# Second-layer attention and its neighbours in a two-layer transformer kernel: products with the low part ordered last, turned probabilities in other PSUM banks, and a result stored in two column halves by two queues

## Chip, cores and metric

One Trainium2 chip, 8 cores, all of which run the same program on their own part of the data. Cores 0 to 3 form one die, cores 4 to 7 the other. The time of a run is the device time of the slowest core, in microseconds (us).

## What is computed

The reference is two transformer layers with residuals and layer norms before and after each block, in float32, on x of 2 x 512 x 512:

```python
x = x + _layernorm(_L0_attn_ref(_layernorm(x), qkvw, qkvb, ow, ob))      # 32 heads of 16
x = x + _layernorm(_L0_ffn_ref(_layernorm(x), w_gate, w_up, w_down))     # octonion, ternary weights, silu(gate) * up
x = x + _layernorm(_L1_attn_ref(_layernorm(x), Wq, ..., Wo))             # causal, 32 heads of 128, 8 key groups, latent k and v
x = x + _layernorm(_L1_ffn_ref(_layernorm(x), W_base, ..., cores))       # base product + low-rank experts weighted by a router
```

## The kernel before

**Precision.** A float32 product is made of three products of rounded halves: each operand has a high part (fp32r copy) and a low part (the remainder). `three` (L285) issues high x high, high x low, low x high for each chunk of the contraction, in that order, into one PSUM bank. The high part of an operand that comes out of PSUM is copied by ScalarE, the remainder is subtracted by VectorE behind it. For weights that come by DMA, ScalarE copies and GpSimd (or VectorE in the first projections) subtracts.

**Stages.** A core holds one batch of 512 tokens. Stage one (`heads_and_attention0`, L318): layer norm, four blocks of transposes (L736), projections of the heads (`project_heads`, L582) and values, attention 0 with SP and ScalarE copying stacks of heads within SBUF (`load_head`, L309). In its head PE also issues matmuls whose results nobody reads (`keep_busy`, L704: 10, 5 and 7 of 512 columns). The last signals `busy_done`, for which the first loads of heads wait. Stage two (`middle`, L1106): output norm, then the feed-forward block in four steps of 128 tokens (`step`, L1262; `gate_up`, L1234), and the latents of the second attention. Stage three (`layer1`, L1471): the second attention for the core's own 128 queries, and the last feed-forward block.

**Second attention.** PE's order is written out at L1784 to L1806. For each of eight groups g of four heads: scores(g), queries(g+1), weigh(g-1) (probabilities times values), keys_of(g+1), turn_queries(g+1), outputs(g-1), turn(g) (ten transposes of the probabilities). Group 0 has its last values in the place of outputs; group 6 has no outputs; in group 7 outputs(5) come. After the loop: half of outputs(6), weigh(7), the other half, outputs(7). The banks: scores 0 to 2, keys 3 (K_BANK), turned queries 4 (QT_BANK), outputs 5, queries 6 (Q_BANK), context 7 (C_BANK). The turned probabilities go to banks 3, 4 and 7 (in the last group 6 instead of 7), so turn(g) waits (L1729 to L1731) for the low keys and low queries of group g+1, which free banks 3 and 4.

ScalarE's order in a group (L1918 to L1939): exponents, high part of query weights, query rows, high context (`context`), high keys, high queries, high turned probabilities, high output weights (`high_o`, L1861). VectorE: masks, maxima, normalise, low context, low keys, low queries, low turned probabilities. GpSimd: low query weights, low output weights. SP loads the output weights of group g into the single buffer `wo_raw` after GpSimd has subtracted those of group g-1 (`load_o`, L1614), and right behind it the query weights of group g+3.

**Tail.** Layer norms on VectorE with the power on GpSimd; PE bridges the first with 23 `keep_busy` matmuls (L1813), transposes, issues 6 more, and multiplies with the router's weights (L1821) when the low part is there, then with the base weights. VectorE normalises and adds, SP stores 128 x 512 outputs by one DMA (L1643).

## Time and profile before

| | us |
|---|---|
| median of 2 runs | 403.24 (402.76 to 403.72) |
| profiled execution | 400.63 |
| its span, slowest core (core 7) | 398.9 |
| spans of the 8 cores | 392.5 to 398.9 |
| PE busy on core 7 | 371.0 |

The profile is of one execution. The page shows the slowest core; any core's rows can be asked for. Times in the timelines are us from the core's first instruction. A row of a timeline merges neighbouring instructions of one kind, with its start, its length, and in brackets the idle time of the engine before it and who ended that. PEclk is the granted clock of PE as a share of 2.4 GHz. In the view by windows, the clock is shown as 1.00 before its first recorded change.

### The profile page before, as it was taken

The page shows a single profiled execution, that of the slowest core. Times are in us where ns is not written, and L with a number is a line of the kernel's source. Part 1 is how long each engine was busy: PE and PEld are TensorE (multiplying, and loading weights), DVE is VectorE, ACT ScalarE, POOL GpSimd, SP SyncE. Part 2 cuts the span into 40 slices and gives each one's busy share as a digit, 9 for nine tenths or more (in the row PEclk, how much of TensorE's full clock was granted, in tenths as well). Part 3 has the DMA queues.
Part 4 walks back from the last instruction along what each step waited for, and adds up shares of the span by engine and source line. Part 5 has one row for each costly group of instructions (what it writes and reads, how often), then busy time and mean ns, then how long its engine had stood idle before and what let it go on. Part 6 is the DMA issues. An engine that isn't in the chain of part 4 may idle for free.

```text
span 398.9 us, 6028 instructions; the slowest of 8 cores (392.5 to 398.9 us)
## 1 busy us (share of the span) xinstructions
PE 371.0 (93%) x2170; PEld 262.5 (66%) x2170; DVE 264.0 (66%) x519; ACT 210.9 (53%) x376; POOL 184.8 (46%) x259
## 2 busy tenths in 40 slices
PE   4999899999999899989999999999999999979892
PEld 3786564444444345778878789777878888768671
DVE  3967987998999841645858554546855866578242
ACT  1641124878888785243443132586766875677200
POOL 3492429555593620105253401075368765876410
PEclk9899996999999989999999999999999999999997
DMA  7976331244340300901100205415053245431000
GB/s 195 323 193 105 56 61 22 43 71 71 67 80 2 108 28 2 313 4 49 58 0 2 105 0 210 150 30 182 1 211 125 107 191 210 141 116 63 0 0 26
DMA packets 13757, 37.13 MB, mean 93 GB/s; under 512 B 3052, under 2 KB 3196, under 8 KB 11424
## 3 DMA queue, kind: packets, MB, share of 16 engines
q1 hardware_dynamic: 13440, 36.35, 31.0%
q10 hardware_dynamic: 288, 0.39, 0.6%
q8 instruction: 17, 0.28, 0.3%
q14 instruction: 12, 0.10, 0.1%
HBM read 30.05 MB, written 0.26 MB: 76 GB/s over the span
## 4 chain that ended last, share of the span: by engine, by line
PE 64%; DVE 13%; ACT 8%; DMA 6%; issue 4%; POOL 3%; SPq 1%; POOLq 0%; ACTq 0%
PE psum L289 19%; PE psum L1243 10%; PE psum L670 9%; PE psum L655 8%; PE psum L1257 6%; DMA ctx<-in_wo 4%; PE psum L634 3%; POOL spare L1649 2%; DVE small L893 2%; DVE m_down L1956 2%; ACT psum L1877 2%; DVE m_up L1956 2%; ACT spare L1871 1%; PE psum L1250 1%; ACT qk L1841 1%
## 5 line engine op out<-in xcount | busy, mean ns | idle before, releaser
L899 DVE TENSOR_REDUCE small<-psum 128x1 f32<-128x512 f32 x100 | 62.3, 682 | 6.6 <-PE psum L634 6.6
L1181 POOL TENSOR_TENSOR ln_rstd<-ln_eps,neghalf 128x1 f32<-128x1 f32 x16 | 8.8, 551 | 82.5 <-DVE ln_eps L1370 82.5
L1649 POOL TENSOR_TENSOR spare<-ctx,spare 128x2048 fp32r<-128x2048 f32 x6 | 27.7, 4623 | 26.8 <-ACT spare L1871 26.8
L1649 POOL TENSOR_TENSOR qk<-ternary,qk 128x2048 fp32r<-128x2048 f32 x8 | 36.8, 4599 | 3.9 <-ACT qk L1841 3.9
L1013 ACT ACTIVATE x_res<-psum 128x512 f32<-128x512 f32 (+1 forms) x56 | 33.5, 661 | 9.3 <-PE psum L655 9.3
L1013 ACT ACTIVATE wkv_raw<-psum 128x512 f32<-128x512 f32 (+1 forms) x58 | 33.0, 635 | 5.7 <-PE psum L655 5.4
L1956 DVE TENSOR_TENSOR m_up<-psum,m_gate 128x512 fp32r<-128x512 f32 (+1 forms) x32 | 18.3, 620 | 24.1 <-ACT m_gate L1883 17.7
L289 PE MATMUL psum<-spare,m_down 128*128 128x512 f32 x120 | 30.5, 401 | 2.2 <-DVE m_down L1956 1.4
L289 PEld LDWEIGHTS psum<-spare,m_down 128*128 128x128 f32 x120 | 21.9, 188 | 9.4 <-DVE m_down L1956 3.4
L1956 DVE TENSOR_TENSOR m_down<-psum,m_down 128x512 fp32r<-128x512 f32 (+1 forms) x24 | 16.3, 690 | 17.5 <-ACT m_down L1859 13.5
L1257 PE MATMUL psum<-m_down,qk 128*128 128x512 f32 x96 | 24.3, 402 | 0.1
L1313 ACT ACTIVATE ternary<-psum,tern_scales 128x512 f32<-128x512 f32 (+1 forms) x12 | 7.7, 640 | 27.4 <-PE psum L1243 27.4
L1883 ACT ACTIVATE m_gate<-psum 128x512 fp32r<-128x512 f32 (+1 forms) x24 | 10.9, 527 | 19.5 <-PE psum L1736 19.5
L289 PE MATMUL psum<-qk,xT_hi 128*128 128x512 f32 x64 | 20.2, 397 | 0.0
L1257 PEld LDWEIGHTS psum<-m_down,qk 128*128 128x128 f32 x96 | 17.4, 188 | 4.3 <-issue 0.5
L1243 PE MATMUL psum<-m_gate,tT_hi 128*128 128x512 f32 (+1 forms) x48 | 18.3, 381 | 1.5 <-DVE tT_lo L1396 1.5
L893 DVE TENSOR_REDUCE small<-psum 128x2 f32<-128x1024 f32 x14 | 16.7, 1218 | 4.1 <-PE psum L634 4.1
L1982 DVE TENSOR_SCALAR x_res<-psum,small 128x512 f32<-128x512 f32 (+3 forms) x32 | 17.6, 551 | 1.1
L1243 PE MATMUL psum<-m_up,tT_lo 128*128 128x512 f32 (+1 forms) x48 | 17.9, 373 | 0.0
L1243 PE MATMUL psum<-m_gate,tT_lo 128*128 128x512 f32 (+1 forms) x48 | 17.9, 373 | 0.0
L1243 PE MATMUL psum<-m_up,tT_hi 128*128 128x512 f32 (+1 forms) x48 | 17.8, 372 | 0.0
L1877 ACT ACTIVATE psum<-psum,small 128x512 f32<-128x512 f32 (+3 forms) x32 | 15.9, 497 | 3.4 <-DVE small L1974 3.4
(256 smaller groups left out, 1021.6 us busy)
## 6 DMA issues: line engine op xcount, KB each, us to landing
ternary<-in_wq SPq DMA_DIRECT2D x7, 1024.0 KB, 8.4
ctx<-in_wo SPq DMA_DIRECT2D x7, 1024.0 KB, 6.4
m_up<-qk SPq DMA_DIRECT2D x30, 64.0 KB, 2.3
spare<-qk SPq DMA_DIRECT2D x24, 64.0 KB, 2.4
v<-in_x SPq DMA_DIRECT2D x2, 512.0 KB, 6.0
ctx<-in_qkvw SPq DMA_DIRECT2D x1, 1024.0 KB, 9.6
wkv_raw<-in_qkvw SPq DMA_DIRECT2D x1, 1024.0 KB, 12.5
x_res<-in_qkvw SPq DMA_DIRECT2D x1, 1024.0 KB, 15.6
```

What stands on the lines that cost most here:

```text
L289: mm = pe.matmul(dst, s, m, start=(start and n == 0), stop=(stop and n == len(steps) - 1))
L655: pe.matmul(bank[again_bank(n, h)], stack[rows, K_SIDE, q * P:(q + 1) * P], stack[rows, Q_SIDE, :], start=True, stop=True).then_inc(rescor ...
L670: mm = pe.matmul(bank[6][h * VW:(h + 1) * VW, of], vst[t % VBUFS][:, q, h, :], pT[n % 2][:, h, of], start=(q == 0 and half == 0), stop=(q ...
L893: dve.tensor_reduce(negmax[t % 2][:, q, 2 * pair:2 * pair + 2], psum[:, 2 * pair:2 * pair + 2, :], AX_X, ALU.max, negate=True).then_inc(ma ...
L899: dve.tensor_reduce(negmax[t % 2][:, q, h:h + 1], bank[first_bank(n, j)], AX_X, ALU.max, negate=True).then_inc(maxed, 1)
L1013: act.activation(pT[n % 2][:, heads, :], psum[:, at:at + width, :], ACT.Exp).then_inc(exped, width)
L1243: mm = pe.matmul(dst, s[:, c, :], mats[c], start=(n == 0), stop=(n == 2 * KC - 1))
L1257: mm = pe.matmul(bank[1][:, :], s[:, n, :], m_down[:, n, :], start=(n == 0 and s is hT_hi), stop=(n == NHC - 1 and s is hT_lo))
L1649: pool.tensor_tensor(flat(lo), flat(raw), flat(hi).bitcast(F32), ALU.subtract).then_inc(sem.sem, 1)
L1877: act.activation(bank[bk][:, at:at + (q + 1) * P], bank[bk][:, at:at + (q + 1) * P], ACT.Exp, bias=negmax[:, q:q + 1], accum_out=den[:, q: ...
L1956: dve.tensor_tensor(dst, src, hi.bitcast(F32), ALU.subtract).then_inc(sem.sem, 1)
L1982: dve.tensor_scalar(probs[:, PROB_AT[q]:PROB_AT[q] + (q + 1) * P], bank[bk][:, at:at + (q + 1) * P], rden[:, q:q + 1], None, ALU.mult).the ...
```

## The change

- A new helper `three_by_part` issues one kind of product over all chunks before the next. Head 0 of the first projections is made of high x high and high x low in its first half, once the high weights are there, and of low x high in its second, which waits for the low weights.
- The fillers of the first stage go from 10, 5 and 7 to one; those ahead of the router's products from 6 to 4.
- In the first step of the feed-forward block, the high x products of gate and up come first and wait only for the high part of x; the low ones follow.
- The turned probabilities go to banks 6, 7 and 3 (in the last group 6, 4 and 3), and turn(g) waits at its start only for the normalised probabilities and for the query rows of group g+1; ahead of the second tile for the low context, ahead of the third for the low keys. queries(g) get a wait for the first turned tile of group g-2.
- weigh puts the products with the low probabilities last; the last group's waits for these only ahead of them. outputs are split into a high part, which waits for the high context, and a low part, which waits for the low. After the loop the high part of outputs(6), eight products, comes before weigh(7), and the low part, four, behind it.
- The router's products are split in the same way.
- The last normalisation and addition are made in two halves of 256 columns. SP stores the first half and ScalarE the second.

```diff
@@ -290,6 +290,16 @@
...
 
+def three_by_part(pe, dst, chunks, parts, start=True, stop=True):
+
+    for n, (s_hi, s_lo, m_hi, m_lo) in enumerate(chunks):
+        for i, x in enumerate(parts):
+            s, m = ((s_hi, m_hi), (s_hi, m_lo), (s_lo, m_hi))[x]
+            mm = pe.matmul(dst, s, m, start=(start and n == 0 and i == 0),
+                           stop=(stop and n == len(chunks) - 1 and i == len(parts) - 1))
+    return mm
+
+
 Q_SIDE, K_SIDE = 0, 1
...
@@ -583,7 +593,8 @@
...
             if half == 0:
-                pe.wait_ge(wk_lo_ok if n == K else wq_lo_ok, chunk + 1)
+                if m:
+                    pe.wait_ge(wk_lo_ok if n == K else wq_lo_ok, chunk + 1)
                 if m == 4:
...
@@ -592,6 +603,15 @@
...
                     pe.wait_ge(out_lo, 5)
+            if m == 0:
+                pairs = [(w_hi[n][:, c, cols], w_lo[n][:, c, cols], xT_hi[:, c, :], xT_lo[:, c, :]) for c in range(KC)]
+                if half == 0:
+                    pe.wait_ge(w_hi_ok, 1)
+                    three_by_part(pe, bank[HEAD_BANKS[m]], pairs, (0, 1), stop=False)
+                else:
+                    pe.wait_ge(wk_lo_ok if n == K else wq_lo_ok, chunk + 1)
+                    three_by_part(pe, bank[HEAD_BANKS[m]], pairs, (2,), start=False).then_inc(proj, 1)
+                return
             chunks = range(half * KC // 2, (half + 1) * KC // 2)
...
@@ -726,7 +746,6 @@
...
         pe.wait_ge(ones_ok, 1)
-        keep_busy(10)
         pe.wait_ge(ident_ok, 1)
...
@@ -735,9 +754,7 @@
...
             mm.then_inc(turned, 1)
-            if t == 1:
-                keep_busy(5)
-        keep_busy(7).then_inc(busy_done, 1)
+        keep_busy(1).then_inc(busy_done, 1)
         pe.wait_ge(xT_lo_ok, QT)
...
@@ -1231,6 +1248,16 @@
...
 
+        def gate_up_opening():
+            pairs = (m_gate, bank[2]), (m_up, bank[5])
+            for s, sem in ((tT_hi, tT_hi_ok), (tT_lo, tT_lo_ok)):
+                pe.wait_ge(sem, 1)
+                for m, b in pairs:
+                    for c in range(KC):
+                        mm = pe.matmul(b[:, :], s[:, c, :], m[:, c, 0:HI, 0:MAIN], start=(s is tT_hi and c == 0),
+                                       stop=(s is tT_lo and c == KC - 1))
+            mm.then_inc(gu_done, 1)
+
         def gate_up(t, g, first):
...
@@ -1260,8 +1287,11 @@
...
         def step(t, first, last):
-            pe.wait_ge(tT_lo_ok, t + 1)
-            gate_up(t, 0, first)
+            if first:
+                gate_up_opening()
+            else:
+                pe.wait_ge(tT_lo_ok, t + 1)
+                gate_up(t, 0, first)
             if first:
...
@@ -1548,13 +1578,17 @@
...
 
+    def TURN_BANK(g):
+
+        return QT_BANK if g == HK - 1 else C_BANK
+
     def turns(g):
 
-        return (3, ((0, 0),)), (4, ((1, 0), (3, 3 * P))), (6 if g == HK - 1 else 7, ((2, 0),))
+        return (Q_BANK, ((0, 0),)), (TURN_BANK(g), ((1, 0), (3, 3 * P))), (K_BANK, ((2, 0),))
 
...
 
-        return (3, 0, 0, 4 * P), (4, 0, 4 * P, 4 * P), (6 if g == HK - 1 else 7, 0, 8 * P, 2 * P)
+        return (Q_BANK, 0, 0, 4 * P), (TURN_BANK(g), 0, 4 * P, 4 * P), (K_BANK, 0, 8 * P, 2 * P)
 
...
@@ -1640,8 +1674,8 @@
...
         sp.wait_ge(*x4_ok.at(1))
-        sp.dma_start(out, x_res[:, 0, :]).then_inc(stored.sem, 16)
-        sp.wait_ge(*stored.at(16))
+        sp.dma_start(out[:, 0:D // 2], x_res[:, 0, 0:D // 2]).then_inc(stored.sem, 16)
+        sp.wait_ge(*stored.at(32))
 
...
@@ -1678,6 +1712,8 @@
...
                 pe.wait_ge(bridge.wq0_lo_ok, KC)
+            if g >= 2:
+                pe.wait_ge(*pT_lo_ok.at(3 * (g - 2) + 1))
             hi, lo = wq_hi[g % 2], wq_lo[g % 2]
...
@@ -1727,9 +1763,13 @@
...
             pe.wait_ge(*normed.at(QT * (g + 1)))
-            pe.wait_ge(*k_lo_ok.at(min(g + 2, HK)))
-            pe.wait_ge(*q_lo_ok.at(min(g + 2, HK)))
+            if g + 1 < HK:
+                pe.wait_ge(*q_rows_ok.at(g + 2))
             for bk, tiles in turns(g):
+                if bk == C_BANK and g:
+                    pe.wait_ge(*c_lo_ok.at(g))
+                if bk == K_BANK:
+                    pe.wait_ge(*k_lo_ok.at(min(g + 2, HK)))
                 for t, at in tiles:
...
@@ -1738,23 +1778,35 @@
...
         def weigh(g):
-            pe.wait_ge(*pT_lo_ok.at(3 * (g + 1)))
+            pe.wait_ge(*(pT_hi_ok if g == HK - 1 else pT_lo_ok).at(3 * (g + 1)))
+            if g == HK - 1:
+                pe.wait_ge(*c_lo_ok.at(g))
             hh, hl, lh = (v_hi, pT_hi), (v_hi, pT_lo), (v_lo, pT_hi)
-            passes = [(0, hh)] + [(t, x) for t in range(1, QT) for x in (hh, hl, lh)] + [(0, hl), (0, lh)]
+            passes = [(t, x) for x in (hh, lh) for t in range(QT)] + [(t, hl) for t in (1, 2, 3, 0)]
             for n, (t, (v, p)) in enumerate(passes):
+                if n == 2 * QT and g == HK - 1:
+                    pe.wait_ge(*pT_lo_ok.at(3 * (g + 1)))
                 mm = pe.matmul(bank[C_BANK][:, t * P:S], v[:, t, g * D1:(g + 1) * D1],
...
 
-        def outputs(g, heads=range(REP)):
+        def output_chunks(g):
+            return [(cT_hi[:, h, :], cT_lo[:, h, :], wo_his[g][:, h, :], wo_los[g][:, h, :]) for h in range(REP)]
+
+        def outputs_high(g):
+            pe.wait_ge(*c_ok.at(g + 1))
+            pe.wait_ge(*wo_lo_ok.at(O_SPLIT.index(g) + 1))
+            three_by_part(pe, bank[O_BANK][:, :], output_chunks(g), (0, 1), start=(g == 0), stop=False)
+
+        def outputs_low(g):
             pe.wait_ge(*c_lo_ok.at(g + 1))
-            pe.wait_ge(*wo_lo_ok.at(O_SPLIT.index(g) + 1))
-            last = REP - 1 in heads
-            mm = three(pe, bank[O_BANK][:, :], [(cT_hi[:, h, :], cT_lo[:, h, :], wo_his[g][:, h, :], wo_los[g][:, h, :])
-                                                for h in heads], start=(g == 0 and 0 in heads), stop=(g == HK - 1 and last))
-            if last:
-                mm.then_inc(o_done.sem, 1)
+            three_by_part(pe, bank[O_BANK][:, :], output_chunks(g), (2,), start=False, stop=(g == HK - 1)
+                          ).then_inc(o_done.sem, 1)
+
+        def outputs(g):
+            outputs_high(g)
+            outputs_low(g)
 
...
@@ -1800,9 +1852,9 @@
...
             turn(g)
-        outputs(HK - 2, range(REP // 2))
+        outputs_high(HK - 2)
         weigh(HK - 1)
-        outputs(HK - 2, range(REP // 2, REP))
+        outputs_low(HK - 2)
         outputs(HK - 1)
...
@@ -1815,11 +1867,13 @@
...
         mm.then_inc(x_turned.sem, 1)
-        keep_busy(6)
+        keep_busy(4)
+        small_chunks = [(tT_hi[:, c, :], tT_lo[:, c, :], ar_hi[:, c, :], ar_lo[:, c, :]) for c in range(KC)]
+        pe.wait_ge(*tT_hi_ok.at(1))
+        pe.wait_ge(*ar_lo_ok.at(1))
+        three_by_part(pe, bank[2][:, 0:NS], small_chunks, (0, 1), stop=False)
         pe.wait_ge(*tT_lo_ok.at(1))
-        pe.wait_ge(*ar_lo_ok.at(1))
-        three(pe, bank[2][:, 0:NS], [(tT_hi[:, c, :], tT_lo[:, c, :], ar_hi[:, c, :], ar_lo[:, c, :])
-                                     for c in range(KC)]).then_inc(small_done.sem, 1)
+        three_by_part(pe, bank[2][:, 0:NS], small_chunks, (2,), start=False).then_inc(small_done.sem, 1)
         pe.wait_ge(*wb_lo_ok.at(1))
...
@@ -1949,6 +2003,8 @@
...
         act.activation(zT, bank[3][:, 0:P], ACT.Copy).then_inc(zT_ok.sem, 1)
+        act.wait_ge(*x4_ok.at(2))
+        act.dma_start(out[:, D // 2:], x_res[:, 0, D // 2:]).then_inc(stored.sem, 16)
 
...
@@ -2048,9 +2104,11 @@
...
         statistics(2, y[:, :])
-        apply(2, y[:, :], y[:, :]).then_inc(applied.sem, 1)
-        dve.wait_ge(*applied.at(3))
-        dve.tensor_tensor(x_own, x_own, y[:, :], ALU.add).then_inc(x4_ok.sem, 1)
+        for half in range(2):
+            of = slice(half * D // 2, (half + 1) * D // 2)
+            apply(2, y[:, of], y[:, of]).then_inc(applied.sem, 1)
+            dve.wait_ge(*applied.at(3 + half))
+            dve.tensor_tensor(x_own[:, of], x_own[:, of], y[:, of], ALU.add).then_inc(x4_ok.sem, 1)
 
```

## Rows read from the trace of the kernel before

**Rows 1.** The page, busy us, share of the span, instructions of each engine: PE's part.

```profile
PE 371.0 (93%) x2170; PEld 262.5 (66%) x2170; DVE 264.0 (66%) x519; ACT 210.9 (53%) x376; POOL 184.8 (46%) x259
```

**Rows 2.** The list of cores: span and mean granted clock.

```profile
core 0: 392.8 us, clock 0.995
core 7: 398.9 us, clock 0.978
```

**Rows 3.** Chain of waits, core 7, head and first step: start, us, what.

```profile
15.13 0.69 DVE xT_lo L819
...
169.88 0.70 DVE tT_lo L1396
```

**Rows 4.** Timeline of PE, core 7, head.

```profile
9.35 1.94 PE L736 MATMUL psum<-ident,ternary 128*128 128x128 f32 x8 [2.77 <-DVE ternary L814]
...
13.81 0.66 PE L736 MATMUL psum<-ident,ternary 128*128 128x128 f32 x4 [0.35 <-DVE ternary L814]
14.22 1.86 PE L707 MATMUL psum<-spare 128*128 128x512 f32 x7
16.57 0.47 PE L289 MATMUL psum<-xT_hi,wkv_hi 128*128 128x512 f32 x1 [0.49 <-DVE m_down L946]
```

**Rows 5.** Timeline of PE, core 7, later: the idle times.

```profile
170.72 0.48 PE L1243 MATMUL psum<-m_gate,tT_hi 128*128 128x512 f32 x1 [1.50 <-DVE tT_lo L1396]
...
281.04 1.28 PE L1736 MATMUL psum<-ident,x_res 128*128 128x128 f32 x10 [0.28 <-DVE tT_lo L1956]
...
294.59 1.25 PE L1736 MATMUL psum<-ident,x_res 128*128 128x128 f32 x10
...
304.61 3.06 PE L289 MATMUL psum<-spare,m_down 128*128 128x512 f32 x12 [0.29 <-DVE m_down L1956]
307.50 0.71 PE L1736 MATMUL psum<-ident,x_res 128*128 128x128 f32 x5
...
358.65 1.28 PE L1736 MATMUL psum<-ident,x_res 128*128 128x128 f32 x10 [1.84 <-DVE tT_lo L1956]
...
374.68 1.67 PE L289 MATMUL psum<-qk,m_down 128*128 128x512 f32 x6 [1.48 <-DVE m_down L1956]
```

**Rows 6.** Timelines of SP, ScalarE and GpSimd, core 7, group 4's output weights.

```profile
328.93 0.33 SPq L1617 DMA_DIRECT2D ctx<-in_wo  x1
...
336.11 1.92 ACT L1871 ACTIVATE spare<-ctx 128x2048 fp32r<-128x2048 f32 x1 [0.81 <-DMA ctx<-in_wo]
...
338.11 4.62 POOL L1649 TENSOR_TENSOR spare<-ctx,spare 128x2048 fp32r<-128x2048 f32 x1 [4.63 <-ACT spare L1871]
```

**Rows 7.** Timeline of ScalarE and DMA issues (us to landing), core 0, 318 to 331 us.

```profile
330.18 1.93 ACT L1871 ACTIVATE spare<-ctx 128x2048 fp32r<-128x2048 f32 x1
...
ctx<-in_wo SPq DMA_DIRECT2D x1, 1024.0 KB, 4.8
```

**Rows 8.** Busy by window, core 7, head: the engines, then PEclk, DMA share, GB/s.

```profile
9.00:10.00 1.00, 0.65 (x3) 0.69 (x4) 1.00 (x3) 0.00 (x0) 0.00 (x0) 0.50 0.94 334
...
13.00:14.00 1.00, 0.65 (x7) 0.41 (x5) 0.75 (x2) 1.00 (x2) 0.00 (x0) 1.00 0.98 365
```

**Rows 9.** Timeline of PE, core 2, head: ten fillers.

```profile
2.67 4.63 PE L707 MATMUL psum<-spare 128*128 128x512 f32 x10 [2.67 <-POOL spare L306]
```

**Rows 10.** Busy by window, core 3.

```profile
62.00:63.00 1.00, 0.87 (x3) 0.29 (x2) 1.00 (x3) 0.31 (x2) 1.00 (x3) 0.76 0.00 0
...
72.00:73.00 1.00, 1.00 (x10) 0.25 (x12) 0.69 (x1) 0.60 (x1) 1.00 (x3) 0.62 0.01 4
```

**Rows 11.** Timelines of VectorE and PE, core 7, ahead of the router's products.

```profile
384.80 0.69 DVE L1956 TENSOR_TENSOR tT_lo<-psum,tT_hi 128x512 fp32r<-128x512 f32 x1 [1.38 <-ACT tT_hi L1946]
...
385.55 0.39 PE L289 MATMUL psum<-m_down,tT_hi 128*128 128x24 f32 x2
```

**Rows 12.** Timeline of VectorE and DMA issues (us to landing), core 7, last stage.

```profile
394.18 0.69 DVE L2053 TENSOR_TENSOR x_res<-x_res 128x512 f32<-128x512 f32 x1
...
out<-x_res SPq DMA_DIRECT2D x1, 256.0 KB, 2.1
```


## Prediction

> **What bounds the kernel now.** I read the page first. Core 7, the slowest, has a span of 398.9 us; the execution took 400.63 us, 2.6 us under the median of 403.24 us. So every sum below is made inside that execution, and its difference is then set on 403.24 us. The page also shows how full TensorE (PE) is: 371.0 us, 93% [rows 1]. Little can be won except where PE stands idle, or in the head and tail, where it waits for short chains of other engines. The list of cores comes next: they end between 392.8 and 398.9 us with one and the same program, and the later core is the one with the lower granted clock [rows 2]. The clock has to be watched.
>
> The chain of waits then gives the head. It goes through the last split of x (VectorE, ends 15.82 [rows 3]), 24 products on PE, and the loads of the first heads. A shift of the first products therefore shifts the rest. PE's timeline shows the starts themselves: the first product of the first head starts at 16.57, after seven fillers and a wait for the low half of the weights [rows 4]. Later the same view has the idle times that the change is aimed at: 1.50 us ahead of the first gate product, 0.29 us in an ordinary group of the second attention, 1.84 us ahead of the turning in group 6, 1.48 us ahead of the last output product [rows 5]. The timelines of SP, ScalarE and GpSimd show a second cycle under the attention, that of the output weights [rows 6, 7].
>
> **Head, products with a remainder last.** Head 0 no longer waits for the low weights: it can start about 0.05 us after 15.82 instead of at 16.57. Gain 0.7 us. Its eight first products take 1.9 us or more and outlast the 0.7 us by which the low weights are late, so no wait is put in the place of the old one. The first heads' loads on SP and ScalarE still wait for the fillers' semaphore, now given before the products start, and still for the low queries and keys after 24 products: these set them.
>
> **Head, fillers.** 21 of 22 fillers go. They compute nothing, and removing their own time gains nothing: the seven end (16.08) before 16.57. But they keep PE's clock up. On core 7 PE rested before 9.35; the granted clock was 0.50 (1.2 GHz of 2.4) at 9 to 10 us, and was back at 1.00 by 13, after transposes and fillers without a pause [rows 4, 8]. Without fillers PE has only sixteen transposes and one filler before 15.9, with gaps between. I expect the projections to begin at 1.2 GHz. Price of that: the ten fillers on core 2 took 4.63 us, about 0.44 us from start to start; the seven at full clock took 1.86 us, about 0.235 us [rows 4, 9]. So t us at the low clock lose t x (1 - 0.235/0.44) = 0.47 t. For t the trace gives 3.1 us as the shortest (9.35 to about 12.4 on core 7) and about 10 us as the longest (core 3, from about 62.5 to 72.6) [rows 8, 10]. Since the projections are dense, as the work from 9.35 was, I take 4.5 us, nearer to the short one: 2.1 us lost. Four transposes cost 0.66 us at the full clock and half of 1.94 us at the low one [rows 4], 0.3 us more on the path to 15.82. The head in all: +2.1 + 0.3 - 0.7 = +1.7 us; bounds +1.05 (t = 3.1) and +4.3 (t = 10), and -0.7 if the clock never falls.
>
> The Trainium skill, "TensorE: Matmul & The Clock Gate", Part 1, says that the throttled clock is the default and that activity lifts it; Part 4 adds that transposes do not count as such activity in the same way. The trace agrees with the first (0.50 behind a rest). By the second my stretch begins with the projections, which is what I took; if the transposes counted fully, the third rival below would hold.
>
> **First gate and up products.** The 1.50 us wait covers ScalarE's copy and VectorE's subtraction. The eight products with the high half now start when the copy is done and the subtraction begins, at 169.88, instead of 170.72 [rows 3, 5]; about 0.09 us of issue stays, so 0.75 us is gained. The eight take 8 x 0.235 = 1.9 us and cover the 0.70 us subtraction. Bounds 0.6 and 0.85 us.
>
> **Attention, groups 0 to 6.** The order of the three turned tiles now is banks 6, 7, 3, so that turning waits no longer for the next group's low queries and keys at its start; outputs start on the high context. In an ordinary group this removes the 0.29 us. PE would then need 12.62 us a group instead of 12.91 (294.59 to 307.50) [rows 5]. Here the second cycle matters. The output weights have one raw buffer: SP loads, ScalarE splits (1.92 us), GpSimd subtracts (4.62 us), and only then SP loads again. On core 7 the load issued at 328.93 landed at about 336.1, 7.2 us, and ScalarE waited 0.81 us for it [rows 6]. One turn is 7.2 + 1.9 + 4.6 + 0.1 = 13.8 us, more than 12.62. ScalarE does that split ahead of the exponentials, so its wait is handed on. On core 7, then, the gaps removed on PE are no gain: what stays is the 0.28 us that turning in group 0 loses to the same wait (281.04), and about 0.2 us of slack in the cycle, 0.5 us together. On core 0 a load takes 4.8 us, a turn is 11.4 us and the split follows its predecessor without a wait [rows 7]. There the whole is gained: 0.28, about 0.6 in group 1, 4 x 0.29 = 1.2, and in group 6 1.84 less what scores still wait for, about 0.7; together 2.7 us. I take core 7's 0.5, since it is the slowest core that makes the time. The new waits inside the turning, for the low context and the low keys ahead of its second and third tile, are over in an ordinary group, because the outputs come in between; in group 6 they lie behind the first four transposes and before scores, whose own wait for the low queries is later still. The new wait of queries(g) for the first turned tile: that tile is out of its bank about 2 us after turning begins, while scores, queued between, end 3 us after it. It costs nothing; should it wait all the same, the bound is the 1.25 us of the turning in each group [rows 5].
>
> **Attention, end.** weigh(7) has eight passes that need no low probabilities, and the last output product no longer waits for VectorE's 0.70 us behind the copy: of the 1.48 us idle 0.7 goes. About 0.3 us more comes from the earlier copy of context 6. Sum 1.0 us; bounds 0.7 and 1.5.
>
> **Router products.** They start behind the ScalarE copy, whose end lets the subtraction begin at 384.80, instead of behind the subtraction, at 385.55 [rows 11]: 0.7 us. Two fillers less, 2 x 0.235 us, let PE be free at about 384.8. The eight high products of 24 columns last until the subtraction is done. Bounds 0.4 and 0.8.
>
> **Output.** Apply and add become four operations of half the width; the add takes 0.69 us, the apply not more [rows 12]. Half the time each would add nothing, the full time each up to 1.4 us; I take 0.2 us. The second half's DMA has half of 256 KB, and the store took 2.1 us from issue to landing; I take 0.1 us off that. Net +0.1 us, bounds -0.4 and +1.4. Beside it, the Trainium skill ("DMA: Bandwidth & Descriptors", "Issuing engines are not separate DMA queues"): transfers started by several engines run on the same 16 DMA engines, and only issue time is saved. By that rule the second queue saves at most the 0.35 us of one issue; I count none of it, as the last half is issued by ScalarE alone.
>
> **Sum.** +1.7 - 0.75 - 0.5 - 1.0 - 0.7 + 0.1 = -1.15 us: 399.5 us in the profiled execution's terms, 402.1 us against the median.
>
> **Rivals.**
> - The loads of output weights stay hidden on the core that ends last, as on core 0: attention gains 2.7 instead of 0.5, 399.9 us. For it: the loads of core 0 [rows 7]; against it: the wait on core 7, which is the slowest. 20%.
> - Slower: the low clock holds longer at the start of the projections. The rest gains 2.85 us, the head costs 0.47 t - 0.4, so it decides from t = 6.9 us on. With the 10 us of core 3: +4.3 - 2.85 = +1.45, 404.7 us. For it: that stretch occurred with PE mostly at work; against it: the projections are denser. 20%.
> - The clock is not lost in the head, so its fillers were idle weight: -0.7 instead of +1.7, in all -3.55, 399.7 us. For it: core 0 shows no fall there in its mean of 0.995; against it: it had the fillers. 12%.
> - My forecast, 402.1 us: 45%, its own range 401.0 to 403.0. The remaining 3% are for something that I don't see.
>
> **How the numbers follow.** The range reaches from below the two faster rivals (399.9 and 399.7, with half a microsecond for the bounds of the smaller terms) to just under the slower one at its full length: 399.2 to 404.4 us leaves out about 2 in 10. A measurement of this kernel can tell about 2%, 8 us, from no change, and all four cases lie within that: faster by over 2% has a chance of 2%, within 2% 96%, slower by over 2% 2%.
>
> **What would show each step.** In the changed kernel's profile: the first head's product starts near 16.0 to 16.2, the granted clock is 0.50 there, and is 1.00 again by about 20.5; the wait ahead of the first gate product is about 0.75 us; the idle 0.29 us ahead of the outputs is gone; a slow core has ScalarE waiting for the output weights in groups 2 to 6, each turn of loads 13 us or more; the last output product starts about 0.8 us after its predecessor's end; the router products start right behind the copy. The forecast is wrong if the clock is at 1.00 at 17 us, if it is still at 0.50 at 23 us, or if the slowest core has 12.6 us between its load issues.

## The result and the profile after

| | before | after |
|---|---|---|
| median | 402.67 us (399.28 to 404.44, 10 runs) | 397.7 us (394.91 to 399.45, 11 runs) |
| ratio, 95% interval | 1 | 0.988 (0.984 to 0.992) |
| profiled execution | 400.63 us | 396.03 us |
| spans of the 8 cores | 392.5 to 398.9 us | 389.2 to 394.2 us |

The kernel became 1.2% faster, 5.0 us; the prediction was 402.1 us, 1.1 us faster than the 403.24 us shown, with a range that ended at 399.2. So it was wrong. By the bound of 2% the change still counts as "the same", as predicted. Times and ratios here and below leave out executions in which the cores of one die had a lower clock and took some per cent longer; only the profile of the kernel with the attention's part alone is of such an execution.

The page of the changed kernel (its slowest core is now core 2), busy time by engine, answers to [rows 1]:

```profile
PE 365.7 (93%) x2147; PEld 258.2 (66%) x2147; DVE 262.8 (67%) x521; ACT 210.5 (53%) x376; POOL 184.7 (47%) x259
```

PE has 23 instructions fewer (21 fillers of the head, two of the tail) and is still busy for 93% of a shorter span. The list of cores, answering to [rows 2]:

```profile
core 0: 393.0 us, clock 0.981
core 1: 389.3 us, clock 0.985
core 2: 394.2 us, clock 0.983
...
core 6: 389.2 us, clock 0.985
```

Before, spans followed the clock. Now cores 1 and 2 have almost the same clock and lie 4.9 us apart. Most of what separates them is found in the second attention.

To see where the time went I read on every core of both traces when the same landmarks start, and took means over the 8 cores. All are starts of rows, of VectorE for the first and of PE's matmuls for the others: the last split of x (`xT_lo`), the first scores of the first attention, the turned maxima, the first and the last turning of x around the feed-forward block, the first transpose of the probabilities of group 0 and the last of group 7 in the second attention, the tail's fillers, the first product of the last pair in the tail (`zT`), the end.

| stretch | before | after | change | predicted |
|---|---|---|---|---|
| start to last split of x | 14.5 | 14.9 | +0.4 | +0.3 |
| to first scores, on to the maxima | 15.5 + 17.2 | 16.6 + 16.8 | +0.75 | +1.4 |
| to first turning of x | 118.8 | 119.2 | +0.45 | 0 |
| feed-forward block | 81.2 | 80.6 | -0.55 | -0.75 |
| to turning of group 0 | 31.1 | 30.7 | -0.45 | } -0.5 |
| turning of group 0 to that of group 7 | 86.1 | 83.25 | -2.85 | } |
| to the tail's fillers | 9.9 | 8.85 | -1.05 | -1.0 |
| to the product with zT | 12.5 | 11.75 | -0.7 | -0.7 |
| to the end | 8.8 | 8.9 | +0.1 | +0.1 |
| sum | 395.5 | 391.6 | -3.9 | -1.15 |

In these means the groups 0 to 6 of the second attention carry nearly the whole error: they gave 3.3 us and not 0.5. The forecast was made for the slowest core, though. From core 7 before to core 2 after (-4.6 us) these groups gave 1.9 us, and the head up to the maxima 0.25 us, where +1.7 was forecast. That is in part the luck of which core ends last: on cores 0 and 7 before, PE waited 0.7 us for a load of heads between the first scores and the maxima, and on no core after.

**An ordinary group.** Timeline of PE, kernel before, core 7, around the row 304.61 of [rows 5], with the row that stands ahead of it:

```profile
303.72 0.60 PE L1692 MATMUL psum<-ident,rows 128*128 128x128 f32 x4
304.61 3.06 PE L289 MATMUL psum<-spare,m_down 128*128 128x512 f32 x12 [0.29 <-DVE m_down L1956]
```

The same view of the changed kernel, core 1, two groups:

```profile
299.63 0.60 PE L1728 MATMUL psum<-ident,rows 128*128 128x128 f32 x4
299.99 3.03 PE L298 MATMUL psum<-spare,m_down 128*128 128x512 f32 x12
...
311.97 0.60 PE L1728 MATMUL psum<-ident,rows 128*128 128x128 f32 x4
312.33 3.03 PE L298 MATMUL psum<-spare,m_down 128*128 128x512 f32 x12
```

Before, the outputs started 0.89 us after the turned queries; after, 0.36 us. That is 0.53 us, and the bracket said 0.29. The reason can be read in the rows: the four transposes are given a length of 0.60, and where nothing waits the next product starts 0.36 after them. So 0.24 us of that length is the modelled end of a pipelined matmul, which overlaps the next one. An idle time in brackets starts only behind it, and is short by as much. The period of a group is 312.33 - 299.99 = 12.34 us against 12.91 [rows 5]; 0.03 of these 0.57 us are the shorter row of products itself (3.03 against 3.06).

**Group 6, and the second cycle.** Changed kernel, core 2: timelines of SP, ScalarE and GpSimd, answering to [rows 6]:

```profile
302.32 0.33 SPq L1651 DMA_DIRECT2D ctx<-in_wo  x1
...
308.48 1.92 ACT L1925 ACTIVATE spare<-ctx 128x2048 fp32r<-128x2048 f32 x1 [1.12 <-DMA ctx<-in_wo]
...
310.47 4.62 POOL L1683 TENSOR_TENSOR spare<-ctx,spare 128x2048 fp32r<-128x2048 f32 x1 [3.63 <-ACT spare L1925]
...
315.12 0.33 SPq L1651 DMA_DIRECT2D ctx<-in_wo  x1
```

The same split on core 1, with no wait:

```profile
304.72 1.93 ACT L1925 ACTIVATE spare<-ctx 128x2048 fp32r<-128x2048 f32 x1
```

One turn on core 2 took 12.80 us. On four cores (0, 2, 5, 7) these loads landed after mostly 5.8 to 6.3 us and ScalarE waited; on the other four after 4.7 to 5.2, no wait, 12.30 to 12.35 us from load to load. Turning of group 0 to the tail's fillers took 92.5 to 94.0 us on the first four and 90.8 to 91.1 on the others. This is the second cycle of the prediction, and it makes 3.1 of the 4.9 us between cores 1 and 2. Another 1.5 us lie between the maxima and the first turning of x (118.6 us on core 1, 120.1 on core 2).

In group 6, on a core without waits in groups 1 to 5, the turning starts 9.57 us after that of group 5 and not 11.47, but that of group 7 then 9.1 to 9.4 us later and not 7.98, so 0.5 to 0.8 us of the 1.9 is kept. The prediction had taken 0.7.

**The other places.** Timeline of PE, core 2: the head (to [rows 4]), the first gate product, group 0's turning, the last output products (to [rows 5]) and the router's products (to [rows 11]):

```profile
15.76 0.80 PE L298 MATMUL psum<-xT_hi,wkv_hi 128*128 128x512 f32 x1 [0.98 <-DVE xT_lo L836]
16.36 0.63 PE L298 MATMUL psum<-xT_lo,wkv_hi 128*128 128x512 f32 x1
16.78 0.63 PE L298 MATMUL psum<-xT_hi,wkv_hi 128*128 128x512 f32 x1
...
18.49 0.57 PE L298 MATMUL psum<-xT_hi,wkv_hi 128*128 128x512 f32 x1
18.90 0.40 PE L298 MATMUL psum<-xT_lo,wkv_hi 128*128 128x512 f32 x1
...
169.69 1.18 PE L1257 MATMUL psum<-m_gate,tT_hi 128*128 128x512 f32 x4 [0.78 <-ACT tT_hi L1327]
...
279.58 1.25 PE L1776 MATMUL psum<-ident,x_res 128*128 128x128 f32 x10
...
370.70 3.04 PE L298 MATMUL psum<-qk,m_down 128*128 128x512 f32 x12 [0.75 <-ACT m_down L1913]
...
380.90 0.99 PE L298 MATMUL psum<-m_down,tT_hi 128*128 128x24 f32 x8
```

In the head the first products stand 0.43 us apart, about the distance of [rows 9]: the low clock of 1.2 GHz, until 18.9 us on this core, 3.1 us. (The view by windows gives 1.00 there, since it shows 1.00 ahead of the first recorded change; here the distance of the matmuls has to be read.) The gate product waits 0.78 us and not 1.50, the last output product 0.75 and not 1.48, and the router's products start 0.09 us after VectorE's subtraction starts (below, 380.81). Timeline of VectorE, core 2, there and in the last stage, answering to [rows 11, 12]:

```profile
380.81 0.69 DVE L2012 TENSOR_TENSOR tT_lo<-psum,tT_hi 128x512 fp32r<-128x512 f32 x1 [1.38 <-ACT tT_hi L2000]
...
389.33 0.43 DVE L2111 TENSOR_TENSOR x_res<-x_res 128x256 f32<-128x256 f32 x1
389.67 0.41 DVE L2082 TENSOR_SCALAR x_res<-x_res,ln_mv,ln_rstd 128x256 f32<-128x256 f32 x1
390.11 0.43 DVE L2111 TENSOR_TENSOR x_res<-x_res 128x256 f32<-128x256 f32 x1
```

An add of half the width takes 0.43 us beside 0.69 us, 62% of the time for 50% of the columns.

### The profile page after: what moved, and what is told of

Read it like the earlier page. It is cut to its first block, busy times and chain, and to the rows that moved or that the text cites. A ratio compares the mean times of both kernels' runs of the same rounds, so it can differ in the third digit from the quotient of the medians.

```text
span 394.2 us, 5989 instructions; the slowest of 8 cores (389.2 to 394.2 us)
## 1 busy us (share of the span) xinstructions
PE 365.7 (93%) x2147; PEld 258.2 (66%) x2147; DVE 262.8 (67%) x521; ACT 210.5 (53%) x376; POOL 184.7 (47%) x259
## 4 chain that ended last, share of the span: by engine, by line
PE 63%; DMA 10%; DVE 9%; POOL 8%; ACT 5%; issue 3%; POOLq 0%; ACTq 0%
PE psum L289 16%; PE psum L1270 9%; DMA ctx<-in_wo 9%; PE psum L690 9%; PE psum L675 8%; POOL spare L1683 7%; PE psum L1284 6%; PE psum L654 3%; ACT spare L1925 3%; PE psum L298 3%; DVE small L910 2%; PE psum L1277 1%; PE psum L709 1%; DMA v<-in_x 1%; PE psum L721 1%
## 5 line engine op out<-in xcount | busy, mean ns | idle before, releaser
L1937 ACT ACTIVATE m_gate<-psum 128x512 fp32r<-128x512 f32 (+1 forms) x24 | 11.0, 528 | 15.4 <-PE psum L1776 15.4
L298 PE MATMUL psum<-spare,m_down 128*128 128x512 f32 x72 | 18.2, 401 | 0.0
L563 POOL TENSOR_SCALAR m_down<-ternary 128x64 fp32r<-128x64 f32 x64 | 15.2, 277 | 4.9 <-PE psum L675 4.9
L654 PE MATMUL psum<-m_up 48*128 48x512 f32 x40 | 16.3, 492 | 0.4 <-DVE small L916 0.3
L1270 PE MATMUL psum<-m_gate,tT_hi 128*128 128x512 f32 (+1 forms) x44 | 16.6, 378 | 0.0
L289 PE MATMUL psum<-m_down,tT_hi 128*128 128x512 f32 (+3 forms) x64 | 15.8, 334 | 0.6 <-DVE m_up L2012 0.4
L1270 PE MATMUL psum<-m_gate,tT_lo 128*128 128x512 f32 (+1 forms) x44 | 16.3, 371 | 0.0
```

Source lines behind the costliest of these rows:

```text
L289: mm = pe.matmul(dst, s, m, start=(start and n == 0), stop=(stop and n == len(steps) - 1))
L298: mm = pe.matmul(dst, s, m, start=(start and n == 0 and i == 0), stop=(stop and n == len(chunks) - 1 and i == len(parts) - 1))
L654: pe.matmul(bank[first_bank(n, j)], stack[rows, Q_SIDE, q * P:(q + 1) * P], stack[rows, K_SIDE, :], start=True, stop=True).then_inc(scored, 1)
L1270: mm = pe.matmul(dst, s[:, c, :], mats[c], start=(n == 0), stop=(n == 2 * KC - 1))
```

## The experiments

**Theory A:** what was won in the attention is the hand-over to the output products (0.53 us a group), and the four late cores are held by the turn of the one raw buffer of output weights. **Theory B:** the bracket was right (0.29), and the rest comes from the clock, the banks or other stages. Beside these, two questions on the head: what the fillers are worth, and what the order of the products is worth.

### The attention's part alone

The kernel before with the hunks of the banks, turn, queries, weigh and outputs.

```diff
-        outputs(HK - 2, range(REP // 2))
+        outputs_high(HK - 2)
         weigh(HK - 1)
-        outputs(HK - 2, range(REP // 2, REP))
+        outputs_low(HK - 2)
```

> The kernel before with the attention part of the change alone: banks 6, 7, 3 for the turned probabilities, the new waits of turning, the new order of weigh, outputs in two parts; head, first gate products, router products and store as before. Theory A (a group of PE work takes 12.35 us instead of 12.91 us, because the gap ahead of the outputs cost 0.57 us a group and not the 0.29 us of idle time that a row shows): from the first turning to the fillers behind the attention a core without waits for output weights takes 90.8 us, as in the changed kernel, instead of 95.4 us; a core with loads of 6 us takes 92.5 to 94 us; the whole is 4 us faster than before. Theory B (most of the 5 us lies in head, router and store): less than 2 us faster.

Measured: ratio 0.989 (0.976 to 1.002), too wide to tell anything by itself. The trace tells it: turning of group 0 to the tail's fillers took 91.4, 91.4 and 91.6 us on cores 0, 5, 6, and 93.2 to 93.5 on cores 1, 4, 7 (cores 2 and 3, whose clock was lower in other stretches, 90.8 and 92.7), load to load 12.33 to 12.36 us where nothing waits. Timeline of PE, core 0:

```profile
300.97 3.03 PE L298 MATMUL psum<-spare,m_down 128*128 128x512 f32 x12
...
313.32 3.03 PE L298 MATMUL psum<-spare,m_down 128*128 128x512 f32 x12
```

12.35 us, as in the changed kernel. So the gain in the groups sits in this part.

### Only the order of outputs and weighing; only the banks and waits

```diff
-            passes = [(0, hh)] + [(t, x) for t in range(1, QT) for x in (hh, hl, lh)] + [(0, hl), (0, lh)]
+            passes = [(t, x) for x in (hh, lh) for t in range(QT)] + [(t, hl) for t in (1, 2, 3, 0)]
```

> The kernel before with only the new order inside the weighing and the output products of the second attention (the high context first, the remainder last); banks, head, gate, router and store stay as before. Theory A, the gap between turn_queries and outputs costs its difference from start to start (0.89 us before, 0.36 after), not the 0.29 us in the bracket: the period of a group on cores whose output weights land in under 5 us falls from 12.91 to 12.35 to 12.45 us, and first to last turning of probabilities from 85.6 to 82.3 to 83.2 us there; from last turning to the fillers of the tail 9.7 falls to about 8.7 to 9.0. Theory B, the bracket was right and the banks give the rest: the period stays at 12.6 us or more and first to last turning at 84.0 us or more.

```diff
-            pe.wait_ge(*k_lo_ok.at(min(g + 2, HK)))
-            pe.wait_ge(*q_lo_ok.at(min(g + 2, HK)))
+            if g + 1 < HK:
+                pe.wait_ge(*q_rows_ok.at(g + 2))
```

> The kernel before with only the banks of the probabilities and the waits of turning and queries changed; outputs and weighing in the old order. Theory A (the hand-over to the outputs is what was won, and the banks win nothing in an ordinary group): the period of a group stays at 12.9 us on cores whose output weights land in under 5 us, and first turning of probabilities to the fillers of the tail is 94.0 to 95.4 us there (95.4 before; 91.2 with only the outputs' order). Theory B, the banks and the order are worth about the same: period 12.6 us, 92.5 to 93.5 us.

| us | before | order only | banks only | changed kernel |
|---|---|---|---|---|
| load to load, no wait | 12.9 | 12.35 | 12.9 | 12.34 |
| last turning of x to turning of group 0 | 31.1 | 31.1 | 30.7 | 30.7 |
| turning of group 0 to the tail's fillers, cores without a wait in groups 1 to 5 | 95.5 | 91.3 to 91.6 | 94.7 to 95.0 | 90.7 to 91.1 |
| one execution | 400.63 | 396.29 | 402.37 | 396.03 |

Timeline of PE, order only, core 0:

```profile
298.16 0.60 PE L1702 MATMUL psum<-ident,rows 128*128 128x128 f32 x4
298.52 3.03 PE L298 MATMUL psum<-spare,m_down 128*128 128x512 f32 x12
...
310.87 3.03 PE L298 MATMUL psum<-spare,m_down 128*128 128x512 f32 x12
```

0.36 us from start to start again. The order of the products gives 3.9 to 4.2 us on such a core; the banks give 0.45 us ahead of group 0 and 0.5 to 0.8 us later by themselves, and about 0.5 of that later part is left beside the order. Theory A holds, and the order has all of the gain in an ordinary group.

### Half of each output weight left out

The changed kernel, but for groups 1 to 6 only half of each block of output weights is loaded (the rest of the buffer keeps old numbers, so these products are not the reference's).

```diff
-            sp.dma_start(wo_raw[:, :, :], a["wo"][g]).then_inc(wo_in.sem, 16)
+            of = slice(0, REP if g == 0 else REP // 2)
+            sp.dma_start(wo_raw[:, of, :], a["wo"][g][:, of, :]).then_inc(wo_in.sem, 16)
```

> The changed kernel with only half of each block of output weights loaded for groups 1 to 6 (the other half of the buffer keeps old values, so that part of the products is with wrong weights): 512 KB instead of 1 MB, no other transfer changed. Theory A (on one core of each pair the period of the attention is load + 6.65 us of splitting, because the load takes 6 us and more): with loads under 5 us every core has 12.35 us between loads, no core waits for the output weights in groups 1 to 5, and all eight cores take 90.8 us from the first turning to the fillers, against 92.5 to 94 us on four cores now. Theory B (the two kinds of cores differ for another reason, such as their clock): four cores stay at 92.5 us or more.

Measured: one execution 394.08 us; turning of group 0 to the tail's fillers 90.0 or 90.1 us on seven cores and 90.7 on the eighth. Timeline of ScalarE, core 2, the split that waited 1.12 us above:

```profile
305.44 1.93 ACT L1926 ACTIVATE spare<-ctx 128x2048 fp32r<-128x2048 f32 x1
```

On seven cores the difference is gone, and with it about 0.8 us on all: ScalarE's wait for the last load was 1.5 to 2.3 us in the changed kernel, and is 0.0 to 0.6 us on these cores. The eighth, core 1, bears the theory out too. Its loads did not come in under 5 us, although they had half the bytes. Core 1, DMA issues from 290 to 350 us:

```profile
ctx<-in_wo SPq DMA_DIRECT2D x5, 512.0 KB, 5.5
```

Those of groups 1 to 3 landed after 5.74, 6.10 and 6.22 us, and the next load was issued 12.42, 12.76 and 12.87 us after each: the landing and 6.65 us. The cycle of the weights costs up to 4 us on a late core.

### The fillers: put back, and taken out alone

```diff
         pe.wait_ge(ones_ok, 1)
+        keep_busy(10)
         pe.wait_ge(ident_ok, 1)
...
             mm.then_inc(turned, 1)
-        keep_busy(1).then_inc(busy_done, 1)
+            if t == 1:
+                keep_busy(5)
+        keep_busy(7).then_inc(busy_done, 1)
```

> The changed kernel with the 10, 5 and 7 fillers of the first stage back. Theory A (the low clock at the start of the projections costs about 2 us of TensorE time): from the end of the last split of x to the first score product 15.0 us or less, against 16.6 us in the changed kernel and 15.5 us before; and the slowest core ends 1 to 2 us earlier than in the changed kernel. Theory B (work behind the head absorbs it): the first score product is earlier, but the end of the kernel moves by less than 0.5 us.

> The changed kernel with the 21 fillers of the head put back, again, since few undisturbed runs of it were had. If the fillers hold the clock through the first projections at a worth of about 1 us: 395.5 to 396.9 us beside 397.7 for the changed kernel, ratio to the kernel before 0.983 to 0.986, last split of x to first scores 15.1 to 15.6 us on all cores (16.6 without). If they are worth nothing in the end, the ratio is 0.987 to 0.989.

The kernel before with only the opposite edit:

> The kernel before with the fillers of the first stage cut from 10, 5 and 7 to one, and nothing else. Theory A (low clock): the projections start at 1.2 GHz, and from the last split of x to the first score product it takes 17.3 us, 0.7 us more than in the changed kernel, which starts on the high weights, and 1.8 us more than before. Theory B (clock not lost): 15.5 us as before.

The first product of a head alone in the new order, the fillers kept:

> The kernel before with only the first head's products in the new order, its fillers kept. The clock is then as before, so the step is seen by itself: if it is worth the 0.7 us by which the low weights were late, last split of x to first scores falls from 15.5 to 14.7 to 14.9 us on all cores. If the loads of the first heads or the low weights of the next head set that stretch, it stays at 15.3 to 15.5 us.

| mean of 8 cores, us | order old | order new |
|---|---|---|
| with fillers: last split of x to first scores | 15.5 | 15.5 |
| without fillers | 17.5 | 16.6 |

The four numbers are a small table of two edits (two of these kernels ran once each: 404.57 us for the new order with fillers, 400.93 us for the old order without). Taking the fillers out costs 2.0 us with the old order and 1.1 us with the new one. The new order is worth nothing while the clock is up, and 0.9 us when it is down; four more kernels, above and below, without fillers and in the new order have 16.8 to 16.9 us in the place of 16.6, so 0.6 to 0.9 us is the safer reading. With the fillers back, the changed kernel took 15.4 us in both profiles, not the 15.0 or less that the first expectation had. For the order alone, PE's timeline of the kernel with the order alone, core 0:

```profile
14.37 0.50 PE L298 MATMUL psum<-xT_hi,wkv_hi 128*128 128x512 f32 x1
...
16.34 1.09 PE L298 MATMUL psum<-xT_hi,m_down 128*128 128x512 f32 x4
17.92 0.50 PE L289 MATMUL psum<-xT_hi,wkv_lo 128*128 128x512 f32 x1 [0.50 <-POOL m_down L531]
```

Head 0 starts earlier, but head 1 then waits 0.50 us for its own low weights, which GpSimd makes (3.00 us for two from 16.12 on in the same trace, for which it had waited on ScalarE). At the low clock PE is late enough to find them ready. I had expected 14.7 to 14.9 us here; that expectation fell.

Without fillers, in the kernel before, core 2, PE's timeline again:

```profile
16.61 0.77 PE L289 MATMUL psum<-xT_hi,wkv_hi 128*128 128x512 f32 x1 [1.67 <-DVE m_down L943]
17.17 0.63 PE L289 MATMUL psum<-xT_lo,wkv_hi 128*128 128x512 f32 x1
...
22.29 0.56 PE L289 MATMUL psum<-xT_lo,wkv_lo 128*128 128x512 f32 x1
22.69 0.41 PE L289 MATMUL psum<-xT_hi,m_down 128*128 128x512 f32 x1
```

Here the low clock lasts about 6 us of products; in the changed kernel on core 2, about 3 us. Over the eight cores, from the first product to the recorded rise of the clock, it was 3.0 to 6.0 us (mean 4.3) without the new order, and 3.1 to 5.3 us (mean 3.9) in the changed kernel. The Trainium skill, "TensorE: Matmul & The Clock Gate", Part 1, has the throttled clock as the state that activity ends; these rows agree.

In the time of the kernel, the fillers are not seen. The kernel with them back has a ratio of 0.987 (0.983 to 0.992), the changed one 0.988. Its first measurement gave 396.42 and 397.19 us. In the mean over the cores they are seen: the spans of all cores are 389.7 us in these seven executions and 391.5 us in twelve of the changed kernel, 1.8 us less, about the 1.7 us that it leads at the first scores (29.9 us from the start, against 31.5). But in the second profile two cores lost 4 to 6 us against the others between 62 and 90 us. Busy by window, core 5 of it, columns as in [rows 8]:

```profile
64.00:90.00 26.00, 26.00 (x139) 8.98 (x139) 16.29 (x28) 13.15 (x25) 16.39 (x55) 0.50 0.19 32
90.00:130.00 40.00, 40.00 (x368) 18.14 (x364) 36.42 (x67) 31.71 (x64) 19.77 (x59) 1.00 0.36 62
```

From the maxima to the first turning of x its cores took 117 to 126 us. The slowest core makes the time, so a stretch of low clock anywhere hides a gain of 1 to 2 us. In the profiles, stretches of over 20 us appeared only in kernels with the fillers, on cores with a mean clock of 0.958 to 0.966 (in the attention's part alone of 0.91 to 0.92). But 6 of the 12 executions of the changed kernel, which has no such fillers, also have one core at 0.962 to 0.966 that makes the time, at 395.9 to 397.7 us. So nothing here shows that the fillers bring them.

### One store

The changed kernel with the last stage of before.

```diff
-        sp.dma_start(out[:, 0:D // 2], x_res[:, 0, 0:D // 2]).then_inc(stored.sem, 16)
-        sp.wait_ge(*stored.at(32))
+        sp.dma_start(out, x_res[:, 0, :]).then_inc(stored.sem, 16)
+        sp.wait_ge(*stored.at(16))
```

> The changed kernel with the output stored by one transfer of SP and one apply and one add, as before. If halving costs the fixed part of two short VectorE operations more than it saves of the store, the time from the last router-side product (zT product) to the last add ends 0.2 to 0.5 us earlier than in the changed kernel, and the store's landing takes 0 to 0.3 us longer; the end of the core 0 to 0.4 us earlier. If halving is a gain, the end is 0.1 to 0.6 us later than in the changed kernel, counted from the zT product on each core.

One execution took 395.47 us. From the product with zT to the end: 8.83 us, mean of 8 cores; in the changed kernel 8.89. Halves stored by two queues are worth nothing here, or lose up to 0.1 us, as the sum had it: the last add starts 0.65 us later, is 0.26 us shorter, and its DMA lands in 1.8 us and not mostly 2.05. No gain from the second queue shows, which agrees with what the prediction cites from the Trainium skill, "DMA: Bandwidth & Descriptors", "Issuing engines are not separate DMA queues". The halving and the second queue were not tried one by one.

### Two ways to shorten the turn of the output weights

First, loads and subtractions by halves, so that half of the buffer is loaded while the other half is being read:

```diff
-            if g:
-                sp.wait_ge(*wo_lo_ok.at(g))
-            sp.dma_start(wo_raw[:, :, :], a["wo"][g]).then_inc(wo_in.sem, 16)
+            for half in range(2):
+                of = slice(half * REP // 2, (half + 1) * REP // 2)
+                if g:
+                    sp.wait_ge(*wo_lo_ok.at(2 * g - 1 + half))
+                sp.dma_start(wo_raw[:, of, :], a["wo"][g][:, of, :]).then_inc(wo_in.sem, 16)
```

> The changed kernel with GpSimd's subtraction of the output weights and SP's load of the next ones made in two halves, so that the first half of the raw buffer is loaded while the second is still being subtracted. Nothing is left out. If the turn of the one raw buffer (landing + 6.65 us) bounds the cores whose loads take 6 us, their turn falls below the 12.35 us of TensorE: then all eight cores take 90.0 to 91.2 us from the first turning of probabilities to the fillers of the tail (before this edit 92.5 to 94.0 on four of them), ScalarE no longer waits for these loads in groups 1 to 5, and the kernel is 0.5 to 2 us faster than the changed one. If contention is one for the whole of the DMA bandwidth of two cores, or GpSimd's two halves cost more than 0.5 us each above half of 4.62, the four cores stay above 92 us.

Measured: ratio 0.988 (0.982 to 0.994), no gain, and 91.8 to 95.7 us from turning to fillers on five cores. Core 1, DMA issues from 290 to 350 us:

```profile
ctx<-in_wo SPq DMA_DIRECT2D x8, 512.0 KB, 5.2
```

Half of the bytes took 5.2 us to land, while on core 2 of the changed kernel the whole took 6.1 (same view):

```profile
ctx<-in_wo SPq DMA_DIRECT2D x4, 1024.0 KB, 6.1
```

So little is left of the head start. The half loads have packets of half the size (the count under 8 KB rises from 159 to 1267 in that stretch), but the mean rates differ little, 159 and 176 GB/s. The kernel with half of each output weight left out has the same half loads, with no second half beside them: there they took a median of 5.5 us on core 1 and 3.2 to 4.5 us on cores 0 and 2. So packets of half the size do not by themselves make a load slow, and 5.5 us needs no second half; what differs between the cores is not shown.

Second, the load stays whole, and ScalarE's split and GpSimd's subtraction go by halves, so that GpSimd starts earlier:

```diff
-            act.activation(flat(wo_his[g]), flat(wo_raws[g]), ACT.Copy).then_inc(wo_hi_ok.sem, 1)
+            for half in range(2):
+                of = slice(half * REP // 2, (half + 1) * REP // 2)
+                act.activation(flat(wo_his[g][:, of, :]), flat(wo_raws[g][:, of, :]), ACT.Copy).then_inc(wo_hi_ok.sem, 1)
```

> The changed kernel with ScalarE's split and GpSimd's subtraction of the output weights in two halves each, so that GpSimd starts about 1 us earlier; the load stays whole. The turn of the raw buffer becomes landing + about 5.8 us instead of landing + 6.65. With landings of 5.8 to 6.3 us on the later core of each pair that is 11.6 to 12.1 us, under the 12.35 us of TensorE: all cores take 90.2 to 91.6 us from the first turning to the fillers of the tail, ScalarE waits for these loads in group 6 alone and under 1.5 us there, and the ratio to the kernel before is 0.981 to 0.986. If the second cycle was not the bound, four cores stay at 92.5 us or more.

Timelines of ScalarE, GpSimd and SP, core 2:

```profile
306.20 2.02 ACT L1930 ACTIVATE spare<-ctx 128x1024 fp32r<-128x1024 f32 x2
...
307.35 4.78 POOL L1683 TENSOR_TENSOR spare<-ctx,spare 128x1024 fp32r<-128x1024 f32 x2 [2.42 <-ACT spare L1930]
...
312.15 0.33 SPq L1651 DMA_DIRECT2D ctx<-in_wo  x1
```

From the split's start to the next load 5.95 us, against 315.12 - 308.48 = 6.64 above: 0.7 us less, paid with 0.1 us more on ScalarE and 0.16 on GpSimd. Turning to the tail's fillers: 90.1 to 90.7 us on six cores, 91.5 and 91.6 on two (whose loads took 6.1 to 7.1 us), mean 90.6 against 92.1. The ratio is 0.986 (0.978 to 0.993). Its interval covers the 0.988 of the changed kernel, so the gain is shown by the stretch, not by the time.

### All that helped together

The changed kernel with the two halves of split and subtraction, the fillers back, one store.

> The changed kernel with the two halves of the split and of the subtraction, the fillers of the head back, and one store. Against the changed kernel: about 1.2 us less in the head on every core, 2 us less on the four cores that waited for output weights, 0.1 us less in the output: 394.0 to 396.0 us, ratio to the kernel before 0.977 to 0.983. If the stretches of low clock between 60 and 140 us decide which core ends last, only part of it shows: ratio 0.983 to 0.987.

Measured: 394.49 us (391.06 to 396.38, 6 runs), before on the same chip 399.8 (398.33 to 404.19, 8 runs); ratio 0.984 (0.978 to 0.991). The list of cores:

```profile
core 2: 387.7 us, clock 0.994
...
core 5: 390.2 us, clock 0.982
...
core 7: 383.8 us, clock 0.995
```

Its ratio is lower than that of the changed kernel, but the intervals overlap. By the profiles the mean span of the eight cores is 387.3 us, against 391.6 after and 395.5 before. 1.3 of these last 4.3 us lie between the maxima and the first turning of x, where no edit lies; 1.3 in turning to fillers, 1.3 in the head up to the maxima, the rest in small parts. Core 5 is the one whose output weights landed in 6.1 to 7.6 us: this cycle still decides in part.

## Why the prediction was wrong

- **The step that failed is "Attention, groups 0 to 6", -0.5 us; it measured -3.3 in the mean of the cores** (-1.9 from slowest core to slowest core). Two of its terms were mis-sized. First, "this removes the 0.29 us. PE would then need 12.62 us": the 0.29 is what the bracket shows behind the modelled end of the transposes; from start to start the loss was 0.53 us, and PE needs 12.34 us. The text had measured fillers from start to start, and not this gap. Second, "One turn is 7.2 + 1.9 + 4.6 + 0.1 = 13.8 us, more than 12.62": the mechanism was right, and the half of output weights left out shows it. But 7.2 us was the landing of one load. In the changed kernel the loads of the late cores took mostly 5.8 to 6.3 us, and a turn is the landing and about 6.65 us, so mostly 12.5 to 12.9 us. That lies under the 12.91 us of before, so these cores too gained up to 0.4 us a group, with the saved waits of groups 0 and 6 on top. The sum also took that cycle as already full on core 7; in the trace of before its five turns took 13.11, 12.93, 12.80, 13.82 and 13.58 us, the last two with landings of 7.2 and 6.9 us, and the others had room to shrink.
- **The rival "loads stay hidden", 399.9 us,** was nearer, and its 2.7 us still too small: the cores without a wait gained 0.45 us ahead of group 0 (0.28 predicted), 0.8 in group 1 (0.6), 4 x 0.56 (4 x 0.29), and 0.5 to 0.8 in group 6 (0.7), about 4.1 us together. From slowest core to slowest core, where the attention gave 1.9 us, the rest of the error lies in the head, as said above.
- **Head, fillers: right in kind, a little too dear.** The clock was lost, as the distances of 0.43 us show, and the stretch up to the last split, which holds the transposes, took 0.4 us more (0.3 predicted). The low clock lasted 3.1 to 5.3 us, 3.9 in the mean (the first recorded rise is at 18.6 to 21.5 us), and I had taken 4.5. By the prediction's own rate that is 0.47 x 3.9 = 1.8 us lost, less 0.7 for the order: 1.1, as measured up to the first scores. **Head, order:** "Gain 0.7 us" was worth 0 at the full clock, since head 1's low weights came next, and 0.6 to 0.9 us at the low clock. Then 0.4 us of the delay was made good before the maxima, against "A shift of the first products therefore shifts the rest". The errors are small in the sum of the means: +1.2 measured, +1.7 predicted. What the prediction cites on transposes and the clock is not tested: no run here separates them from the gaps between them.
- **The slower rival** (low clock of 6.9 us or more) did not come about in the changed kernel's head, where 5.3 us was the longest; in the kernel before without fillers it was 6.0. **The rival without a loss of clock** fell.
- **First gate and up products** -0.55 (-0.75), **attention, end** -1.05 (-1.0), **router** -0.7 (-0.7), **output** +0.1 (+0.1): these steps held. In the first three PE had waited for a VectorE operation of 0.7 us, and the gain was about that operation's time, with 0.3 us more at the attention's end, as the sum had it.
- **The signs** that the prediction named: the low clock at the first product and the wait of 0.78 us at the gate came; the first product itself started earlier than the 16.0 to 16.2 us named, at 15.76 us on core 2, right behind the split; "ScalarE waiting for the output weights" came on four cores; "each turn 13 us or more" did not (one of five on core 2, 13.73 us). The slowest core had 12.55 to 13.73 us between its loads, mean 12.95: nearer to the 12.6 that was to refute the forecast than to its 13.8.
- The +0.45 us between the maxima and the first turning of x belongs to no step: no edit lies there. The cores took 116.6 to 120.3 us before and 117.3 to 120.2 us after, longer where the clock was low for longer.

## What to carry to other kernels

Measure a gap on TensorE from start to start against the same pair of rows where nothing waits; the idle time in brackets leaves out the overlap of a pipelined matmul with the next one, here 0.24 of 0.53 us, and a loop multiplies the error. When a second cycle bounds a loop, take its duration from all its turns on all cores, not from the worst row of the worst core, and compare it with the old period as well as the new one. An edit that starts work earlier at the head of a chain is worth only what the next arrival behind it allows.

## What was not expected of the hardware

- The same transfer of 1 MB landed in 4.7 to 5.2 us on four cores and in 5.8 to 7.1 us on the other four, with one late core in each of the pairs 0-1, 2-3, 4-5 and 6-7. In the kernel with only the order changed, the late ones were 1, 2 and 4. That the partner's loads are the reason fits, but was not tried.
- Loading half of the bytes took 5.2 us on such a core, and 5.5 us where no other half ran beside it, nearly as long as the whole.
- In one profile TensorE's clock was at 1.2 GHz for the whole of 64 to 90 us, 26 us in which PE was busy all the time, after 1.00 at 61 to 62 us; from the maxima to the first turning of x that core took 126.1 us, 6 us more than the slowest one of the changed kernel and more than any edit of this change gave.
